# Maxima transposed into spare columns of the score tiles instead of a bank of their own

**Profiler page.** The page is one execution under the profiler, slowest core; times in us unless marked ns, Lnnn a source line. Parts: engine busy times, 40 slices in busy tenths (PEclk is TensorE's granted clock), DMA queues, the critical chain, the costliest instruction groups (busy, mean ns, idle before and its releaser), DMA issues.

```text
span 249.9 us, 6652 instructions; the slowest of 8 cores (247.6 to 249.9 us)
## 1 busy us (share of the span) xinstructions
PE 226.7 (91%) x2548; PEld 166.4 (67%) x2548; DVE 147.5 (59%) x458; ACT 153.8 (62%) x421; POOL 87.4 (35%) x140
## 2 busy tenths in 40 slices
PE   6357788989869999999999999999999999999993
PEld 6324444756558888787567878775688787588851
DVE  2489658678785657775997675459765412800012
ACT  3433767766778867977768879887678542033310
POOL 6103648556855963494412121112211210000000
PEclk9997999999997999999999999999999999999999
DMA  6973659710653575137112300000110000110002
GB/s 148 221 220 70 173 124 354 192 56 31 178 162 87 146 206 118 45 84 216 39 45 79 84 13 0 3 0 3 42 45 4 1 3 0 42 45 3 0 0 84
DMA packets 12191, 21.01 MB, mean 84 GB/s; under 512 B 2240, under 2 KB 2240, under 8 KB 12160
## 3 DMA queue, kind: packets, MB, share of 16 engines
q1 hardware_dynamic: 12160, 20.59, 30.1%
HBM read 13.38 MB, written 2.10 MB: 62 GB/s over the span
## 4 chain that ended last, share of the span: by engine, by line
PE 80%; DVE 6%; ACT 6%; issue 3%; DMA 3%; POOL 1%; SPq 0%; DVEq 0%; ACTq 0%
PE f_bank L802 33%; PE f_bank L817 10%; PE t_bank L838 9%; PE o_bank L893 9%; PE s_bank L872 6%; PE t_bank L906 3%; PE m_bank L781 3%; DMA ctx_sb<-in_ctx 3%; PE m_bank L749 2%; ACT probs_t L494 2%; PE f_bank L846 2%; PE m_bank L770 2%; ACT queries L519 1%; ACT k_split L543 1%; PE s_bank L860 1%
## 5 line engine op out<-in xcount | busy, mean ns | idle before, releaser
L652 DVE CUSTOM_DVE_ANT_0 masked<-s_bank,mask 128x256 f32<-128x256 f32 (+1 forms) x128 | 60.4, 486 | 14.7 <-PE s_bank L872 12.5
L494 ACT ACTIVATE probs_t<-t_bank 128x256 f32<-128x256 f32 (+1 forms) x128 | 54.3, 434 | 3.6 <-PE t_bank L838 3.1
L471 ACT ACTIVATE hq<-f_bank,b_sb 128x256 fp8e4<-128x256 f32 x64 | 30.3, 473 | 39.6 <-PE f_bank L802 39.4
L437 POOL TENSOR_SCALAR_AFFINE_SELECT probs_t<-probs_t 128x512 f32<-128x512 f32 x48 | 30.1, 643 | 62.8 <-ACT probs_t L494 62.8
L838 PE MATMUL t_bank<-queries,keys 128*128 128x128 f16 x320 | 39.8, 223 | 8.0 <-ACT probs_t L494 8.0
L501 ACT ACTIVATE masked<-masked,nbias 128x256 f32<-128x256 f32 (+1 forms) x80 | 44.2, 553 | 1.4 <-DVE nbias L652 1.4
L872 PE MATMUL s_bank<-keys,queries 96*128 96x256 f16 (+1 forms) x128 | 39.4, 308 | 4.0 <-DVE nmax L652 2.3
L838 PEld LDWEIGHTS t_bank<-queries,keys 128*128 128x128 f16 x320 | 22.9, 98 | 24.0 <-ACT probs_t L494 13.4
L802 PE MATMUL f_bank<-xt_hi,w_hi 128*128 128x256 f16 x256 | 38.4, 272 | 0.1
L802 PE MATMUL f_bank<-xt_lo,w_hi 128*128 128x256 f16 x256 | 38.4, 272 | 0.0
L802 PE MATMUL f_bank<-xt_hi,w_lo 128*128 128x256 f16 x256 | 38.4, 272 | 0.0
(11 more groups left out here) (83 smaller groups left out, 295.7 us busy)
## 6 DMA issues: line engine op xcount, KB each, us to landing
y<-in_L_ffn_w SPq DMA_DIRECT2D x20, 256.0 KB, 3.3
hq<-in_L_ffn_w SPq DMA_DIRECT2D x12, 256.0 KB, 4.3
ctx_sb<-in_ctx SPq DMA_DIRECT2D x8, 256.0 KB, 6.8
x<-in_x SPq DMA_DIRECT2D x8, 256.0 KB, 6.7
out_y<-y SPq DMA_DIRECT2D x8, 256.0 KB, 2.0
queries<-packed_q SPq DMA_DIRECT2D x14, 128.0 KB, 2.4
keys<-packed_k SPq DMA_DIRECT2D x12, 128.0 KB, 3.0
queries<-packed_q SPq DMA_DIRECT2D x14, 64.0 KB, 2.8
```

Of the source, the lines that this page charges most:

```text
L437: nc.gpsimd.affine_select(out=corner, in_=corner, compare_op=ALU.is_ge, fill=0.0, base=0, pattern=[[0, GRP], [-1 if before else 1, P]], ch ...
L471: nc.scalar.activation(hq[:, f, s % 2, :], f_bank[(f + 1) % 2][:, 0:HALF * P], ACT.Relu, bias=b1_sb[:, f:f + 1], saturate=False).then_inc( ...
L494: nc.scalar.activation(probs_t[:, u % PROBS, h % GRP, 0:width * P], tile[:, 0:width * P], ACT.Exp, scale=SCALE).then_inc(expt_done, 1)
L652: nc.vector.tensor_tensor_reduce(masked[:, m % 3, 0:width * P], tile[:, 0:width * P], mask[:, col:col + width * P], scale, BIG, ALU.add, A ...
```

**Timings so far.**

| what | value |
|---|---|
| time, median of 3 | 250.97 us |
| profiled execution: time, span of the core shown | 251.63 us, 249.9 us |
| busy: TensorE, ScalarE, VectorE, GpSimd | 226.7, 153.8, 147.5, 87.4 us |
| TensorE busy in 20 to 45, 45 to 85 and 160 to 240 us | 20.22 of 25, 35.73 of 40, 79.88 of 80 us |
| transposes of maxima (L770), 128*32 | 32, of 0.23 us each |
| row copies: ScalarE (L519), VectorE (L626) | 12 of 0.59 us, 20 of 0.43 us |
| waits of TensorE in L838 for the exponential (L494) | 8.0 us in 13 times |
| L770 in the chain that ended last | 2% of the span |

**Reference program.**

```python
x = x + tanh(g_xattn) * attention(layernorm(x), ctx, ctx)    # 16 heads of 32, |i - j| <= 128
x = x + tanh(g_ffn) * ffn(layernorm(x))
# attention: w = softmax(where(mask, q k^T / sqrt(32), -1e9)); out = w v
# ffn: h = relu(x w1^T + b1); quantize(quantize(h, 4, 3) quantize(w2, 4, 3)^T + quantize(b2))
```

**Change tried.** The transpose writes float16 into columns 448 to 511 of a tile that the slot fills anyway: the t_bank tile for the first twelve units, the s_bank tile for the others. It uses the whole array (`nmax` is widened to 128 columns, of which the last 32 hold the maxima, so that they land in partitions 96 to 127). It is issued at the head of the slot instead of at its end. The copy of the rows stands behind the exponential (ScalarE) or the maximum (VectorE) of the same tile, and the tile's next use waits for the copy too.

```diff
--- before.py
+++ after.py
@@ -48,7 +48,6 @@
 EXP_LAG = 2
 NMAX_LAG = GRP
 NMAXT_LAG = GRP + 2
-ROWS_LAG = GRP + 2
 ST_LAG = 8
 EXPT_LAG = ST_LAG + 1
 SELECT_LAG = EXPT_LAG + GRP - 1
@@ -56,6 +55,7 @@
 ONES_LAG = PV_LAG + 1
 PICK_AT = HEADS - GRP + ONES_LAG + 2
 SPARE = 3 * P
+MAXIMA = slice(512 - P // 2, 512)
 
 LAST_PV = HEADS - GRP + PV_LAG
 OUT_COPY_AT = LAST_PV + 1
@@ -143,8 +143,14 @@
 
         return [n for n in range(BLOCKS) if t == HEADS * n + PICK_AT and sums_on_pe(GROUPS * n)]
 
-    T_TILES = [t for t in range(FFN_AT + FFN_SLOTS * HALVES) if head(t, ST_LAG, BLOCKS) or ones_due(t)]
-    S_TILES = [t for t in range(FFN_AT + FFN_SLOTS * HALVES) if head(t, 0, BLOCKS) or picks_due(t)]
+    def maxima_due(t, beside_transposed):
+
+        return [(n, g, u) for n, g, u in unit(t, NMAXT_LAG, BLOCKS) if sums_on_pe(u) == beside_transposed]
+
+    T_TILES = [t for t in range(FFN_AT + FFN_SLOTS * HALVES)
+               if head(t, ST_LAG, BLOCKS) or ones_due(t) or maxima_due(t, True)]
+    S_TILES = [t for t in range(FFN_AT + FFN_SLOTS * HALVES)
+               if head(t, 0, BLOCKS) or picks_due(t) or maxima_due(t, False)]
 
     CLOCK = range(K_HI_AT, FFN_AT + FFN_SLOTS * HALVES + 4)
 
@@ -179,7 +185,7 @@
         hq = sb("hq", [P, FT, 2, HALF * P], F8)
         masked = sb("masked", [P, 3, 3 * P], F32)
         probs_t = sb("probs_t", [P, PROBS, GRP, 3 * P], F32)
-        nmax = sb("nmax", [P, 2, P - ROWS], F16)
+        nmax = sb("nmax", [P, 2, P], F16)
         out_t = sb("out_t", [P, GROUPS * P], F32)
         sums_t = sb("sums_t", [P, GROUPS * P], F32)
         attn = sb("attn", [P, D], F32)
@@ -268,8 +274,8 @@
 
             return block.rearrange("p (o e) t -> p o e t", o=2)[:, :, g * GRP // 2:(g + 1) * GRP // 2, :]
 
-        def nmax_broadcast():
-            rows = m_bank[ROWS:P, :].bitcast(F16)[:, 0:P]
+        def nmax_broadcast(tile):
+            rows = tile[ROWS:P, MAXIMA].bitcast(F16)
             return rows.unsqueeze(1).unsqueeze(1).broadcast_to([P - ROWS, 2, GRP // 2, P])
 
         def k_rows_of(n):
@@ -321,7 +327,6 @@
         for t in CLOCK:
             jobs += [(t, 3, "kT", n) for n in key_due(t, KT_AT, BLOCKS)]
             jobs += [(t, 2, "qT", n) for n in query_due(t, QT_AT, BLOCKS)]
-        jobs += [(GRP * u + NMAXT_LAG, 3, "nmaxT", u) for u in range(BLOCKS * GROUPS)]
         jobs.sort()
 
         def split_bank(kind, n):
@@ -493,6 +498,10 @@
                                 act.wait_ge(sums_done, u - PROBS + 1)
                         nc.scalar.activation(probs_t[:, u % PROBS, h % GRP, 0:width * P], tile[:, 0:width * P],
                                              ACT.Exp, scale=SCALE).then_inc(expt_done, 1)
+                    for n, g, u in maxima_due(t - 1, True):
+                        act.wait_ge(nmaxT_done, u + 1)
+                        nc.scalar.activation(group_of(queries[ROWS:P, n % QUERIES], g), nmax_broadcast(tile),
+                                             ACT.Copy).then_inc(nmax_rows, 1)
 
                 for n, h, m in head(t, EXP_LAG, BLOCKS):
                     if not sums_on_pe(m // GRP):
@@ -512,12 +521,6 @@
                         act.wait_ge(ffn1_done, FT * (n // HALF - 1))
                     nc.scalar.activation(xt_of(xt_hi, n), m_bank[:].rearrange("p (c t) -> p c t", c=DC),
                                          ACT.Copy).then_inc(xt_hi_done, 1)
-
-                for n, g, u in unit(t, ROWS_LAG, BLOCKS):
-                    if sums_on_pe(u):
-                        act.wait_ge(nmaxT_done, u + 1)
-                        nc.scalar.activation(
-                            group_of(queries[ROWS:P, n % QUERIES], g), nmax_broadcast(), ACT.Copy).then_inc(nmax_rows, 1)
 
                 for n in query_due(t, Q_HI_AT, BLOCKS):
                     act.wait_ge(norm1_done, n + 1)
@@ -620,17 +623,11 @@
                     nc.vector.tensor_tensor(xt_of(xt_lo, n), m_bank[:].rearrange("p (c t) -> p c t", c=DC),
                                             xt_of(xt_hi, n), ALU.subtract).then_inc(xt_lo_done, 1)
 
-                for n, g, u in unit(t, ROWS_LAG, BLOCKS):
-                    if not sums_on_pe(u):
-                        dve.wait_ge(nmaxT_done, u + 1)
-                        nc.vector.tensor_copy(
-                            group_of(queries[ROWS:P, n % QUERIES], g), nmax_broadcast()).then_inc(nmax_rows, 1)
-
                 for n, g, u in unit(t, NMAX_LAG, BLOCKS):
                     if not sums_on_pe(u):
                         dve.wait_ge(max_done, GRP * (u + 1))
                         dve.wait_ge(nmaxT_done, u - 1)
-                        nc.vector.tensor_scalar(nmax[:, u % 2, 0:GRP], nbias[:, GRP * u:GRP * (u + 1)], 1 / SCALE, None,
+                        nc.vector.tensor_scalar(nmax[:, u % 2, ROWS:ROWS + GRP], nbias[:, GRP * u:GRP * (u + 1)], 1 / SCALE, None,
                                                 ALU.mult).then_inc(nmax_hi_done, 1)
 
                 if t in S_TILES:
@@ -644,7 +641,7 @@
                                 dve.wait_ge(nmax_ready, 1)
                             if h % GRP == 0 and u >= 2:
                                 dve.wait_ge(nmaxT_done, u - 1)
-                            scale, least = -1.0, nmax[:, u % 2, h % GRP:h % GRP + 1]
+                            scale, least = -1.0, nmax[:, u % 2, ROWS + h % GRP:ROWS + h % GRP + 1]
                         else:
                             if not sums_on_pe((m - 3) // GRP):
                                 dve.wait_ge(exp_done, m - 3 - PE_SUMS * GRP + 1)
@@ -652,6 +649,9 @@
                         nc.vector.tensor_tensor_reduce(masked[:, m % 3, 0:width * P], tile[:, 0:width * P],
                                                        mask[:, col:col + width * P], scale, BIG, ALU.add, ALU.min,
                                                        accum_out=least).then_inc(max_done, 1)
+                    for n, g, u in maxima_due(t, False):
+                        dve.wait_ge(nmaxT_done, u + 1)
+                        nc.vector.tensor_copy(group_of(queries[ROWS:P, n % QUERIES], g), nmax_broadcast(tile)).then_inc(nmax_rows, 1)
                     for n in picks_due(t):
                         dve.wait_ge(sums_picked, n + 1)
                         if n > 0:
@@ -703,8 +703,8 @@
                 for n, g, u in unit(t, NMAX_LAG, BLOCKS):
                     if not sums_on_pe(u):
                         dve.wait_ge(nmax_hi_done, u - PE_SUMS + 1)
-                        nc.vector.scalar_tensor_tensor(out=nmax[:, u % 2, GRP:2 * GRP], in0=nbias[:, GRP * u:GRP * (u + 1)],
-                                                       scalar=1 / SCALE, in1=nmax[:, u % 2, 0:GRP], op0=ALU.mult,
+                        nc.vector.scalar_tensor_tensor(out=nmax[:, u % 2, ROWS + GRP:ROWS + 2 * GRP], in0=nbias[:, GRP * u:GRP * (u + 1)],
+                                                       scalar=1 / SCALE, in1=nmax[:, u % 2, ROWS:ROWS + GRP], op0=ALU.mult,
                                                        op1=ALU.subtract).then_inc(nmax_done, 1)
 
                 for n in query_due(t, Q_LO_AT, BLOCKS):
@@ -730,8 +730,6 @@
                         pe.wait_ge(q_packed, n - Q_DIRECT + 1)
                     elif kind == "out":
                         pe.wait_ge(attn_done, n + 1)
-                    elif kind == "nmaxT":
-                        pe.wait_ge(nmax_rows, n + 1)
                     else:
                         pe.wait_ge(xt_lo_done, n + 1)
 
@@ -742,6 +740,12 @@
                         pe.wait_ge(expt_done, m + 1)
                     for u in ones_due(T_TILES[k - 2]):
                         pe.wait_ge(sums_copied, u + 1)
+                    for _, _, u in maxima_due(T_TILES[k - 2], True):
+                        pe.wait_ge(nmax_rows, u + 1)
+
+            def transpose_maxima(tile, u):
+
+                nc.tensor.transpose(tile[:, MAXIMA].bitcast(F16), nmax[:, u % 2, :], ident16[:]).then_inc(nmaxT_done, 1)
 
             def transpose_pairs(to, split):
 
@@ -761,14 +765,6 @@
                     elif kind == "qT":
                         pe.wait_ge(q_lo_done, n + 1)
                         transpose_pairs(split_bank(kind, n), q_split[:, n % 2]).then_inc(qT_done, 1)
-                    elif kind == "nmaxT":
-
-                        if sums_on_pe(n):
-                            pe.wait_ge(max_done, GRP * (n + 1))
-                        else:
-                            pe.wait_ge(nmax_done, n - PE_SUMS + 1)
-                        nc.tensor.transpose(m_bank[ROWS:P, :].bitcast(F16)[:, 0:P], nmax[:, n % 2, :],
-                                            ident16[:]).then_inc(nmaxT_done, 1)
                     else:
 
 
@@ -826,6 +822,11 @@
                     k = T_TILES.index(t)
                     tile = t_bank[k % 2]
                     wait_t_bank(k)
+                    for _, _, u in maxima_due(t, True):
+                        if u == 0:
+                            pe.wait_ge(nmax_ready, 1)
```

(7 more changed lines are left out.)

**Forecast.** The prediction took TensorE to bound the kernel from 85 us on. Its terms summed as 251.0 - 3.8 - 1.2 = 246.0 us, with a range of 243.4 to 248.8 us in 8 of 10 cases.

**Outcome.** Run time went down by 1.2%.

The changed kernel takes 247.88 us against 250.69 us of the kernel before, a ratio of 0.988 (95% interval 0.9847 to 0.9912): it is faster by about 1.2%, some 3 us. The four runs lie at 247.14, 247.40, 248.36 and 279.57 us; in the last one a die ran at a lower clock, and the ratio leaves it out. The profiled execution took 247.14 us.

A forecast was written before the change was run, and what follows sets the result against it.

The forecast's parts named there:

- One transpose in 32 columns costs 0.25 us of TensorE, one in the full array 0.06 us: Beside the feed-forward: the removed 32-column transpose costs about 0.25 us of TensorE, the added whole-array one about 0.06 us.
- Twenty such savings, 3.8 us, lie on the path: Feed-forward: 20 of 32 maxima transposes each save 0.19 us of TensorE, 3.8 us, if the gap goes with the shape.
- the one on the moved work: Row copies: VectorE's 23.4 us and ScalarE's 6.7 us of waiting for the transposes should go, as it comes first in the slot.
- VectorE's wait of 23.4 us buys little: Row copies on VectorE: its 23.4 us wait for the transposes goes but buys little, VectorE being hardly on the path.
- 1.2 us for the time ahead of the feed-forward: First twelve units: part of ScalarE's 6.7 us wait comes back, 1.2 us with the transposes there.
- The way to the slower side: First twelve copies, 0.59 us each, exposed ahead of the next score tile: 7.1 us, giving 254.3 us; chance of slower 0.08.
- The two terms together: The 3.8 us saved beside the feed-forward and the 1.2 us taken for ScalarE's wait and the transposes ahead of it.

**Why the prediction was right or wrong.**

Forecast were 246.0 us, with 243.4 to 248.8 us as the range; 247.88 us were measured, inside it, with a gain of 2.8 us where 5.0 us were forecast.

The main cause of the outcome is the shape of the transpose. With the shape changed alone, in the old bank and at the old place, the kernel took 247.03 us; with the place changed alone, and the old shape, it took 251.18 us; the kernel before took 250.56 us on the same chip, and the full change 247.88 us against 250.69 us. The shape gives the gain, and the new place adds nothing to it that shows in the time: over the runs the mean span of all cores is 247.5 us before, 244.1 us with the shape alone, 243.9 us with both and 248.1 us with the place alone.

The feed-forward stretch is the time from the first to the last feed-forward matmul; 20 of the 32 transposes stand beside it, with 19 spans from one to the next.

- *One transpose in 32 columns costs 0.25 us of TensorE, one in the full array 0.06 us.* Right. In the 15 of the 19 spans in which VectorE does not have the layernorm statistics of a later block the changed kernel needs (91.95 - 88.82) / 15 = 0.21 us less, and with the shape alone (91.95 - 88.97) / 15 = 0.20 us; the place alone leaves them at 91.86 us. In the kernel before, TensorE has 8.5 us of idle time before 31 transposes for which the trace shows no cause; with the shape alone it has none. The Trainium skill, TensorEngine Tiling (Array Packing), section Key Properties, says that changing the tiling mode drains TensorE. The traces agree with that.
- *Twenty such savings, 3.8 us, lie on the path.* Mis-sized; the feed-forward stretch became 158.6 - 155.5 = 3.1 us shorter on five cores. The step that failed is the one on the moved work: it counted that VectorE and ScalarE would stop waiting for the transpose, "since the transpose now comes first in the slot", and set no price on TensorE waiting there for its input. At three of the twenty transposes TensorE waited for VectorE's `nmax`, 1.32 and 0.76 us within the stretch and 0.3 to 1.6 us right ahead of it. The four spans around them, which should have lost 4 x 0.21 = 0.84 us, grew by (12.66 + 12.62) - (12.32 + 12.52) = 0.44 us, so 1.28 us were given back.
- These waits are not the whole of that: with `nmax` finished earlier the 2.1 us were gone, and the stretch stayed at 155.3 to 155.9 us, as TensorE then waited 1.0 us for VectorE's next maxima and ScalarE's next exponential. At these two places TensorE is held by VectorE, by its waits, and not by its own stream. With the shape alone, and the transpose still at the end of the slot, the four spans gained 24.84 - 24.51 = 0.33 us only, where a free path would have given 0.84 us. With these statistics moved two slots ahead, the first two of the four came down by 0.73 us, the other two not; which work of VectorE holds those was not isolated.
- *VectorE's wait of 23.4 us buys little.* Right: it fell to 0.3 us, and with the place alone the kernel was slower by 0.6 us than before. The reason given, that VectorE is hardly on the path, does not hold at the two places above.
- *1.2 us for the time ahead of the feed-forward.* Right in size: from the first score matmul to the first feed-forward matmul it took a mean of 62.3 us in place of 63.8 us; the shape alone gives 63.1 us, the place alone 62.7 us. Each figure is from one execution, whose cores lie 0.6 to 2.2 us apart, so how the 1.5 us divide between the two is not settled.
- *The way to the slower side*, twelve copies of 0.59 us exposed: it did not come. TensorE waits for these copies now, 4.3 us in 8 times, but it waited 8.0 us in 13 times for the exponential before, and 1.1 us in 4 times now.
- The two terms together, 3.1 + 1.5 = 4.6 us, are near the 5.0 us forecast, yet the kernel gained only 2.8 to 3.0 us. The time is that of the slowest core. Over all cores of 13 runs before and the 3 runs after that the ratio counts, the mean span fell from 247.5 to 243.9 us, but the mean of the slowest core's only from 248.8 to 245.9 us. In the profiled execution three cores, the slowest among them, had the lower clock (0.53 of the full one from 76 to 79 us in one of them) at the beginning of the feed-forward stretch and needed 157.2 us for it, 1.7 us more. Before, such a drop came ahead of the stretch, where TensorE has time to spare. The late drop goes with TensorE's wait for `nmax` at the transpose right ahead of the stretch, the step that the prediction left without a price: in one execution of each of the six kernels, eight cores each, it stands on five of the six cores that waited 1.58 us there (three of four in the changed kernel, both with the place alone) and on none of the other 42. With `nmax` finished earlier, or the statistics moved, the wait there was 0.7 us at most, no core had the late drop, and the mean span of all cores was 242.5 us. That the wait brings the drop is not shown: one core waited as long and kept its clock, and no run changed this wait alone.

**What to carry to other kernels.**

A lone matmul that uses fewer columns of the array than its neighbours can cost TensorE far more than its own columns (here 0.25 us against 0.06 us), and the place to read it is the start of the next matmul, not its own duration: a whole-array form that computes columns nobody needs can be the cheaper one. An instruction moved to the head of its slot exposes the lateness of its input as idle time of its engine: here that made waits of 1.32 and 0.76 us for `nmax`, where with the transpose at the end of the slot there were none. And when such a wait is taken away and the stretch stays as long, look at what other work of the engine that was waited for stands in the way: moving the statistics helped at one of two places, moving the late instruction alone did not shorten the stretch.

**What the runs showed of the hardware.**

- Of two changes of shape in this stream only that of the columns costs: a matmul of 96*128 among those of 128*128 follows without a gap (90.63 to 90.74 us in the changed kernel, 0.11 us, as two 128*128 matmuls of half its columns from 90.46 to 90.57 us), while a single 128*32 among them costs about 0.2 us more than a 128*128. Fewer rows than 96 were not tried.
- TensorE's clock fell to the lower of its two levels (1.2 GHz) after a stretch in which it was busy in part only (13.19 of 18 us from 56 to 74 us on core 2, at a granted clock of 1.00); core 6 of the same execution, busy 13.72 of those 18 us, kept 1.00, and what decides between them is not shown. The drop cost 1.7 us where TensorE was the limit, and nothing that could be seen ahead of the feed-forward, where it waits for others: the cores that had it there did not take longer from the first score to the first feed-forward matmul (62.1 to 63.0 us against 61.7 to 63.0 us).
